# Decoder layer on one core: attention and feed-forward in one block, their first and last stages in shared rounds, engine orders rewritten

**Profiler page.** How to read it: one execution, slowest core, us unless ns; L and a number is a source line. 1 busy time by engine, 2 the same in 40 slices (tenths; PEclk the granted TensorE clock), 3 DMA queues, 4 the chain that set the end, 5 groups by cost and what they waited for, 6 DMA issues and landing times. The chain is left out here.

```text
span 370.6 us, 7092 instructions
## 1 busy us (share of the span) xinstructions
PE 307.3 (83%) x2086; PEld 208.7 (56%) x2086; DVE 287.7 (78%) x786; ACT 225.4 (61%) x506; POOL 172.0 (46%) x205
## 2 busy tenths in 40 slices
PE   3598887999999999999997525676899999998874
PEld 1244453655546555465543413545689989977762
DVE  2376568888999889888998771289899999999442
ACT  1147773886667866678685431455467767765443
POOL 2133213352443524434343431047999789798600
PEclk9989999999999999999999956689999999999999
DMA  7990000000000000000001000000000000000000
GB/s 217 255 349 5 1 2 0 16 2 15 16 15 16 2 15 17 14 16 2 17 14 30 14 1 1 0 2 0 2 1 30 16 18 28 17 16 28 30 29 29
DMA packets 13637, 12.00 MB, mean 32 GB/s; under 512 B 2000, under 2 KB 13008, under 8 KB 13600
## 3 DMA queue, kind: packets, MB, share of 16 engines
q1 hardware_dynamic: 13600, 11.56, 10.4%
HBM read 9.46 MB, written 2.10 MB: 31 GB/s over the span
## 5 line engine op out<-in xcount | busy, mean ns | idle before, releaser
L972 POOL TENSOR_TENSOR c_h<-c_h 128x512 f32<-128x512 f32 x32 | 40.0, 1273 | 6.9 <-DVE c_h L1289 6.9
L981 POOL TENSOR_TENSOR c_h<-c_h 128x512 f32<-128x512 f32 x32 | 40.0, 1272 | 0.0
L306 POOL TENSOR_TENSOR b_ev_in<-b_e_in,b_vT 128x256 f32<-128x256 f32 x16 | 13.2, 827 | 53.4 <-ACT b_e_in L428 53.4
L319 POOL TENSOR_TENSOR a_g_diag<-a_g_max,diag_mask 80x512 f32<-80x512 f32 x16 | 20.3, 1269 | 36.0 <-DVE a_g_max L778 36.0
L400 ACT ACTIVATE a_p_ts<-wide,a_less 128x128 f32<-128x128 f32 x128 | 34.7, 393 | 2.5 <-DVE a_less L762 2.4
L1163 PE MATMUL wide<-had,c_h 128*128 128x128 f32 x256 | 31.9, 278 | 2.5 <-DVE c_yo L1335 2.5
L1163 PEld LDWEIGHTS wide<-had,c_h 128*128 128x128 f32 x256 | 29.8, 192 | 4.4 <-issue 4.1
L607 PE MATMUL bank<-w_o,a_att 128*128 128x256 f32 x128 | 31.5, 390 | 0.8 <-DVE x_res L861 0.8
L1270 DVE SCALAR_TENSOR_TENSOR c_z<-wide,w_step,c_s_row 128x512 f32<-128x512 f32 x32 | 23.8, 745 | 8.4 <-PE wide L1139 7.5
L1139 PE MATMUL wide<-c_q_T,w_tern_all 128*128 128x256 bf16 x192 | 28.1, 281 | 0.9 <-DVE c_z L1270 0.6
L504 PE MATMUL bank<-w_qkv,a_xT 128*128 128x384 f32 x64 | 27.6, 558 | 1.5 <-DVE w_qkv L688 1.2
(11 more groups left out here) (156 smaller groups left out, 856.6 us busy)
## 6 DMA issues: line engine op xcount, KB each, us to landing
x_res<-in_x SPq DMA_DIRECT2D x4, 512.0 KB, 6.8
b_vT<-in_ctxT SPq DMA_DIRECT2D x16, 128.0 KB, 2.2
out<-c_yo SPq DMA_DIRECT2D x16, 128.0 KB, 1.7
w_raw_all<-in_wg SPq DMA_DIRECT2D x1, 1024.0 KB, 7.8
w_raw_all<-in_wu SPq DMA_DIRECT2D x1, 1024.0 KB, 9.8
w_raw_all<-in_wd SPq DMA_DIRECT2D x1, 1024.0 KB, 11.9
w_o_raw<-in_Wo SPq DMA_DIRECT2D x4, 128.0 KB, 6.4
w_in<-in_Wq SPq DMA_DIRECT2D x1, 256.0 KB, 3.8
```

Source lines behind the costliest of these rows:

```text
L319: nc.gpsimd.tensor_tensor(cut(g_diag[p]), spread(g_max[p][:, :], 1, REP), cut(diag_mask), ALU.mult).then_inc(A["gd"], 1)
L972: nc.gpsimd.tensor_tensor(h2[:, q, s, :], h1[:, q, :], h1[:, q + 2, :], ALU.subtract if s else ALU.add).then_inc(d_l2[q][s], 1)
L981: nc.gpsimd.tensor_tensor(h3[p][:, s, o, :], h2[:, 0, s, :], h2[:, 1, s, :], ALU.subtract if o else ALU.add).then_inc(d_l3[s], 1)
```

**Starting point.**

| what | value |
|---|---|
| time, median of 3 runs (range) | 374.42 us (373.37 to 375.66) |
| the profiled execution: its own time | 372.37 us |
| the profiled execution: its span | 370.6 us |
| busy PE, DVE, ACT, POOL | 307.3, 287.7, 225.4, 172.0 us |
| second residual of a turn (L861, x16), first and last start | 76.6 and 223.4 us |
| Hadamard product of a pair (L1118, 8 matmuls) started at 225.97 and at 251.56 us | 3.62 us and 1.89 us |

**Computes.**

```python
x = x + attn(layernorm(x), Wq, Wk, Wv, Wo, head_scales)   # softmax(q k) mixed with softmax of an outer "geo" score
x = x + wkv(k=layernorm(x), v=ctx)                        # scan over the 128 time steps
def h_bitlinear(x, w):
    return einsum('bsh,oh->bso', act_quant(fwht(x)), weight_quant(w))
h = layernorm(x)
x = x + h_bitlinear(silu(h_bitlinear(h, w_gate)) * h_bitlinear(h, w_up), w_down)
```

**Modification.** The two blocks become one. The feed-forward tiles no longer have all their own SBUF: the large ones are views of attention tiles and of the raw weights. The pipeline helper now runs both parts in one sequence of rounds; pair 0 enters its first numbered stage in round 20. PE works on turn u from stage 2 (`turn_x`) to 9 (`turn_y`) and on pair u from stage 2 to 6, so its last attention rounds are 18 to 24 and its first feed-forward rounds 22 to 24. One-time waits on attention semaphores guard tiles and banks that pass from one part to the other. On every engine the order of the operations within a round is another, and so is the stage number of many. The amount of computation is the same.

```diff
-def pipeline(eng, n, stages, peeled, body):
-    at = lambda u: (u, u % 2) if 0 <= u < n else None
-    for r in range(peeled):
-        body(*(at(r - s) for s in range(stages)))
...
+def both(stages, start, later, body):
+    at = lambda u, n: (u, u % 2) if 0 <= u < n else None
+    for r in range(start + NB // 2 + later - 1):
+        body([at(r - s, NB) for s in range(stages)], [at(r - start - s, NB // 2) for s in range(later)])
...
+            x3T = [w_o_raw[:, 2 * n:2 * n + 2, :].rearrange("p i c -> p (i c)") for n in range(2)]
+            qm = [e_g[0][:, 2 * C * n:2 * C * (n + 1)] for n in range(2)]
+            dg = [e_g[1][:, TOK * n:TOK * (n + 1)] for n in range(2)]
+            z = [p_ts[0][:, 2 * TOK * n:2 * TOK * (n + 1)] for n in range(2)]
+            sl = [p_ts[1][:, 2 * TOK * n:2 * TOK * (n + 1)] for n in range(2)]
+            h1 = w_raw_all[:, 0:NW].rearrange("p (k n) -> p k n", k=FQ)
+            qm2 = e_s
...
-            turn = hx = bank[0]
-            gate, up = wide[:, 0, 0:512], (wide[:, 0, 512:1024], bank[1][:, :])
+            f_turn = hx = wide[:, 0, 0:512]
+            gate, up = bank[0][:, :], (wide[:, 0, 512:1024], bank[1][:, :])
...
+                def ff_turn_x(u, p):
+                    if u == 0:
+                        pe.wait_ge(A["mx"], NB)
+                        pe.wait_ge(A["ps"], 8 * NB)
+                    pe.wait_ge(A["x2"], 2 * u + 2)
...
+                def ff_gates(u, p, j):
+                    if u == 0 and j == 0:
+                        pe.wait_ge(s_tern, PIECES)
+                        pe.wait_ge(A["att"], NB)
...
+                def ff_ups(u, p, j):
+                    if u == 0 and j == 1:
+                        pe.wait_ge(A["x2"], NB)
...
+                # PE, one round (each line stands under "if a[s]/f[s] is not None")
+                def body(a, f):
+                        ff_hadamard(*f[6], 1, 0)
+                        turn_y(*a[9])
+                        score(*a[4])
+                        turn_rotated(*a[3])
+                        turn_x(*a[2])
+                        turn_keys(*a[8])
+                        turn_ends(*a[3])
+                        ff_turn_q(*f[3])
+                        ff_ups(*f[4], 1)
+                        ff_turn2(*f[6], 0)
+                        ff_spread_scales(*f[3])
+                        ff_gates(*f[3], 0)
+                        ff_ups(*f[4], 2)
+                        ff_turn_x(*f[2])
+                        output(*a[7])
+                        ff_gates(*f[3], 1)
+                        ff_project_down(*f[6], 0)
+                        ff_ups(*f[4], 3)
+                        weighted(*a[5])
+                        ff_transform(*f[2])
+                        ff_turn2(*f[6], 1)
+                        project(*a[2])
+                        ff_gates(*f[3], 2)
+                        mask_geo(*a[3])
+                        ff_hadamard(*f[5], 0, 1)
+                        mask_scores(*a[3])
+                        turn_weights(*a[4])
+                        ff_hadamard(*f[5], 0, 0)
+                        sums(*a[5])
+                        score_geo(*a[3])
+                        ff_project_down(*f[6], 1)
+                        ff_ups(*f[3], 0)
+                        ff_gates(*f[3], 3)
+                        ff_hadamard(*f[5], 1, 1)
+                both(10, 20, 8, body)
```

More of the change, by code:

```diff
@@ new lines, in decoder_layer @@
+            hs = sa("c_hs", [P, TOK])
+            h1 = w_raw_all[:, 0:NW].rearrange("p (k n) -> p k n", k=FQ)
+            h2 = w_junk.rearrange("p (q s n) -> p q s n", q=2, s=2)
+            h3 = [w_raw_all[:, NW * (1 + n):NW * (2 + n)].rearrange("p (s o n) -> p s o n", s=2, o=2) for n in range(2)]
+            am2 = sa("c_am2", [P, 2])
+            fac = ph.enter_context(nc.sbuf_tensor("c_fac", [P, NB], F32))
+            r2 = sa("c_r2", [P, 2])
+            rcp2 = sa("c_rcp2", [P, 2])
+            qs2 = sa("c_qs2", [P, 2])
@@ new lines, in decoder_layer @@
+            os_ = sa("c_os", [P, 2])
+            qm2 = e_s
+            q2T = sa("c_q2T", [P, FF], BF16)
+            yo = [e_g[1][:, 2 * TOK + C * n:2 * TOK + C * (n + 1)] for n in range(2)]
+            f_turn = hx = wide[:, 0, 0:512]
+            turn_s = wide[:, 0, 0:TOK]
+            gate, up = bank[0][:, :], (wide[:, 0, 512:1024], bank[1][:, :])
+            down = [wide[:, 1 + i, 0:C] for i in range(2)]
+            names = "ssq ve rstd t x3T hx am amc rcp qs fac qm dg tq ts qT srow g u z sl hp bf".split()
@@ new lines, in decoder_layer @@
+            D = {n: sem(f"sc_{n}") for n in names}
+            each = lambda n: [sem(f"sc_{n}{i}") for i in range(2)]
+            d_had, d_am2, d_r2, d_rcp2, d_qs2, d_os, d_qm2, d_t2, d_q2T, d_dn, d_yo = (
+                each(n) for n in "had am2 r2 rcp2 qs2 os qm2 t2 q2T dn yo".split())
+            d_l2 = [each(f"l2_{q}") for q in range(2)]
+            d_l3 = each("l3_")
+            s_y = [sem(f"s_y{i}") for i in range(2)]
+            s_rn = sem("s_rn")
+            s_pre = sem("s_pre")
@@ L224, in decoder_layer @@
+            s_stp = sem("s_step")
             block = ph.enter_context(nc.Block())
@@ L263, in _ @@
                     load(u, u % 2)
+                for u in range(NP):
+                    for i in range(2):
+                        sp.wait_ge(d_yo[i], u + 1)
+                        sp.dma_start(out[2 * u + i, :, :], yo[i][:, :]).then_inc(s_y[i], 16)
+                for i in range(2):
+                    sp.wait_ge(s_y[i], 16 * NP)
             @block.gpsimd
             def _(pool):
+                nc.gpsimd.memset(round_n[:, :], -ROUND).then_inc(s_rn, 1)
                 for p in range(2):
@@ L339, in _, with ff_level2, ff_level3 @@
-                pipeline(pool, NB, 7, NB, body)
+                def ff_level2(u, p, q, s):
+                    need(pool, D["bf"], 8 * u + 4 * (q + 1))
+                    need(pool, d_l3[s], 2 * u)
+                    nc.gpsimd.tensor_tensor(h2[:, q, s, :], h1[:, q, :], h1[:, q + 2, :],
+                                            ALU.subtract if s else ALU.add).then_inc(d_l2[q][s], 1)
+                def ff_level3(u, p, s, o):
+                    need(pool, d_l2[0][s], u + 1)
+                    need(pool, d_l2[1][s], u + 1)
+                    need(pool, d_had[0], 2 * (u - 1))
+                    need(pool, d_had[1], 2 * (u - 1))
+                    nc.gpsimd.tensor_tensor(h3[p][:, s, o, :], h2[:, 0, s, :], h2[:, 1, s, :],
+                                            ALU.subtract if o else ALU.add).then_inc(d_l3[s], 1)
@@ new lines, in body @@
+                def body(a, f):
+                    if a[7] is not None:
+                        present(*a[7])
+                        history(*a[7])
+                    if a[2] is not None:
+                        diagonal(*a[2])
+                    if a[6] is not None:
+                        deviation2(*a[6])
+                    if f[4] is not None:
+                        ff_level3(*f[4], 1, 1)
+                        ff_level3(*f[4], 0, 0)
+                        ff_level3(*f[4], 1, 0)
+                        ff_level3(*f[4], 0, 1)
+                    if a[1] is not None:
+                        queries(*a[1])
+                    if f[3] is not None:
+                        ff_level2(*f[3], 0, 0)
+                        ff_level2(*f[3], 0, 1)
+                    if f[1] is not None:
+                        ff_deviation(*f[1])
+                    if f[3] is not None:
+                        ff_level2(*f[3], 1, 1)
+                    if f[1] is not None:
+                        ff_diagonals(*f[1])
+                    if f[3] is not None:
+                        ff_level2(*f[3], 1, 0)
+                    if a[1] is not None:
+                        keys(*a[1])
@@ L472, in _, with ff_rows_of_x, ff_squares @@
-                pipeline(act, NB, 7, NB, body)
+                def ff_rows_of_x(u, p):
+                    if u == 0:
+                        act.wait_ge(s_wox, REP)
+                    need(act, D["t"], u + 1)
+                    need(act, D["hx"], u - 1)
+                    nc.scalar.copy(x3T[p][:, :], f_turn[:, :]).then_inc(D["x3T"], 1)
+                def ff_squares(u, p, i):
+                    need(act, D["hx"], u + 1)
+                    need(act, D["ve"], u - 1)
+                    need(act, D["ssq"], 2 * u + i)
+                    nc.scalar.activation(sq_junk[:, 1:C], hx[:, i * C + 1:(i + 1) * C], ACT.Square,
+                                         accum_out=ssq[p][:, i:i + 1]).then_inc(D["ssq"], 1)
@@ new lines, in ff_quantised @@
+                def ff_quantised(u, p, i):
+                    if u == 0 and i == 0:
+                        act.wait_ge(A["pn"], NB)
+                        act.wait_ge(A["pd"], NB)
+                        for a in qm:
+                            nc.scalar.copy(a.rearrange("t (i c) -> t i c", i=2)[:, :, 0:1], spread(round_c[:, :], 1, 2)).then_inc(s_pre, 1)
```

(241 more changed lines are left out.)

563 lines of the change are left out of this document (109 added, 454 removed).

**Outcome.** Faster: a run takes 4.1% less time than it did.

| what | before | after |
|---|---|---|
| time, median | 373.89 us (4 runs) | 358.03 us (4 runs, 356.25 to 361.09) |
| ratio, 95% interval | | 0.9591 (0.9536 to 0.9646) |
| the profiled execution: time, span | 372.37, 370.6 us | 361.09, 359.3 us |
| pair 0's first transposition starts | 224.15 us | 211.05 us |
| pair 0's first gated product starts | 237.87 us | 224.60 us |

A forecast was written before the change was run, and what follows sets the result against it. Dependent chains, not a full engine, were taken to bound the border, and PE the full attention rounds. 374.4 - 13 (earlier pair 0) - 3 (clock) + 1.5 (interleaving, deeper pipeline) gave about 360, less 1 for orders: 359 us, 8 in 10 between 349 and 369.

The forecast's parts named there:

- the overlap at the border: Between attention and feed-forward, pair 0 starts beside the last turns instead of after them; 13 us of the border vanish.
- What bounds the border is chains, not an engine: Between 210 and 240 us, dependent operations set the end; PE is busy only about half the time.
- Pair 0's first transposition comes 13 us earlier, its first gated product near 225 us: At the border, the transposition follows turn 14's `turn_keys` in round 22; an unchanged chain of 13.7 us leads to the product.
- The last turn is finished near 224 us: At the attention part's end, the last second residual comes at about 224 us, about when pair 0's first gated product lands.
- pair 0 is hardly held up: After the border, the upward products waiting for the last second residual, about 224 us, lose hardly any time.
- A higher clock gives pair 0's chain another 2 to 4 us; interleaving costs it 1 to 2: At the border, the Hadamard product falls from 3.62 towards 1.89 us; interleaving delays both parts' chains by 1 to 2 us.
- PE has less empty time and keeps a higher clock: At the border, fuller PE should raise the granted clock from 0.54 to 0.66, for another 2 to 4 us.
- The orders in the full rounds are worth 1 us: Within the full rounds, new orders may shift time either way; a gain of a microsecond was taken.
- The way to a slower kernel, one exposed wait of 0.8 us in every full round,: Over 16 turns and 8 pairs, rewritten orders cost 19 us, ending near 378 us; slower by over 0.5% had chance 0.07.

**Why the prediction was right, and where its sum was off.**

The total was right: 359 us forecast, 358.03 measured. The main cause is the one named, the overlap at the border, where pair 0 of the feed-forward part starts 13.1 us earlier, beside the last attention turns. With all new orders kept but pair 0 three rounds later, so that no round holds both parts, the kernel took 369.88 us, 11.9 us more than the changed kernel. By the ratios the step is 0.9865 to 0.9591, some 10 us. The other terms of the sum were sized wrongly, and their errors cancelled; that the total came within 1 us is partly luck.

- *What bounds the border is chains, not an engine.* Right. Between 210 and 240 us PE was busy 15.7 of 30 us before and 22.5 after, with 53 and 108 matmuls: there was room for pair 0's work beside the last turns.
- *Pair 0's first transposition comes 13 us earlier, its first gated product near 225 us.* Right: 224.15 became 211.05 us, and 237.87 became 224.60. Counted from turn 10's second residual, the gated product came 13.7 us earlier than before, 12.5 of them due to the overlap.
- *The last turn is finished near 224 us.* Wrong: its second residual came at 231.57 us. Each engine takes its list in order. Turn 15's denominator was ready to run at 222.8 us, but stood in DVE's list behind pair 0's first gated product, which waited for PE until 224.60; its result then waited 2.1 us in PE's list behind pair 1's Hadamard product and products of pair 0. The turn took 12.3 us behind its predecessor where it had taken 5.4. The conclusion that pair 0 is hardly held up still held in effect: pair 1's first gated product followed pair 0's after 11.7 us (12.4 before).
- *A higher clock gives pair 0's chain another 2 to 4 us; interleaving costs it 1 to 2.* The cost was sized rightly, the clock was not, and it is the step that failed. The Hadamard product fell from 3.62 to 1.89 us, a gain of 1.7 where the sum had 3, and nothing else in the chain gained: the three products behind it (the transposition of the quantised rows, the scales, the first gate product) took 1.12, 1.19 and 1.06 us before and 1.09, 1.19 and 1.06 after the change, at a granted clock of 0.66 between 220 and 230 us. The interleaving took 1.4 us back: PE ran turn 15's output product (2.52 us) between pair 0's first transposition and its Hadamard product, which started 3.21 us behind the transposition instead of 1.82. So the chain from first transposition to first gated product took 13.55 us instead of 13.72, and the two terms, +3 and -1.5 in the sum, came to 0.2 us. Where pair 0 started one or three rounds later, no such product stood between, and the Hadamard product took 3.75 us; so the faster clock may itself be owed to that product. This was not tried.
- *PE has less empty time and keeps a higher clock.* In part. Between 210 and 220 us the granted clock was 0.50, the lower of the two levels (1.2 and 2.4 GHz), with PE busy 2.79 us in the kernel without overlap, and 0.84 with it busy 6.89 us in the changed one. "TensorE: Matmul & The Clock Gate" (Part 1) of the Trainium skill says that TensorE's clock is throttled by default and released by activity; these two rows agree. The busy share of such a stretch does not give the clock, though: with PE busy 8.17 of the next 10 us the changed kernel had only 0.66, and with the new attention orders alone it was 0.68 with PE busy 2.53 us between 210 and 220 us.
- *The orders in the full rounds are worth 1 us.* Too small. The kernel with all new orders but no overlap was 4.1 us below before (369.88 against 373.99, ratio 0.9865, interval 0.979 to 0.9941). The new attention orders alone, put into the kernel before, took 369.00 us, 5.0 us less, as a full turn fell from 11.48 to 10.97 us. PE's busy time in a turn stayed at 10.9 us; what went was its idle time, 0.59 us a turn before and 0.08 after. The new feed-forward orders alone took 375.53, no measurable difference (ratio 1.0025), with a full pair at 14.17 instead of 13.81 us. Part of the shorter turn comes from two DVE operations that had started while a GpSimd operation was running. In the new order the scan starts first and fell from 1215 to 660 ns, and the sum meets a shorter one and fell from 923 to 510. Moving one GpSimd product alone, in the kernel before, shortened the scan to 682 ns and the turn to 11.17 us, and gave 372.0 us in all, which does not stand clear of no change.
- *The way to a slower kernel, one exposed wait of 0.8 us in every full round,* did not occur in the attention part. In the feed-forward part it did in small: 0.35 us for each pair.

So the forecast sum of 13 + 3 - 1.5 + 1 = 15.5 us stands against some 10 to 12 us from the overlap and some 4 us from the orders. The two profiled executions, 11.3 us apart, divide without a rest: at turn 10's second residual the changed kernel was 0.4 us behind, from there to pair 0's first gated product it gained 13.7 us, and from there to the end it lost 2.0 us (134.7 instead of 132.7) with its longer pair rounds.

**What to carry to other kernels.**

Where one pipelined part drains and the next one fills, both are chains that leave the engines half empty, and starting the second in the first one's last rounds gains about the time by which its first instruction moves. The filled drain need not speed up either chain: size the gain by that shift, and set against a clock bonus what the operations that now stand in between cost (here 1.7 us gained and 1.4 lost). Look for the operation of the old part that now stands behind a waiting one of the new part in the same list. When orders change, also compare the duration of each DVE operation between the traces: one that takes twice its usual time because it starts beside a running GpSimd operation is a cost that another order can remove. It shortens the kernel only as far as the busiest engine waits for it: here DVE's two operations lost 0.97 us in a turn, and the turn 0.51.

**What the runs showed of the hardware.**

A DVE operation on two SBUF tensors stretched when it started while GpSimd worked on SBUF, and a GpSimd operation stretched when the DVE one started first. The same scan of 128x258 took 0.68 us with GpSimd idle, and 1.22 us when it started 0.24 us into a GpSimd product of 0.91 us; it ended 0.55 us behind the product. When it started 0.07 us ahead of another GpSimd product (80x512, called `diagonal` in the kernel), it took 0.66 us, and that product 1.66 us instead of 1.27. The same sum of 128x256 took 0.41 us at its shortest. It ended 0.27 to 0.29 us behind the GpSimd operation during which it had started: it took 0.92 and 1.16 us beside `diagonal`, started 0.62 and 0.40 us into it, and 0.51 us beside a product of 0.73 us. "SBUF — State Buffer" (Who interferes with whom) of the Trainium skill states that DVE and GpSimd share one pair of SBUF ports as an exclusive lock, and that a DVE instruction with two SBUF inputs contends with a GpSimd instruction that reads SBUF. The traces agree in that the later of the two ended well behind the first, the scan by nearly its own duration.

The granted clock also fell inside the attention part, in some executions. In the profiled execution of the changed kernel it was 0.94 between 60 and 120 us, with PE busy 27.64 and 28.78 of 30 us, while the kernel before had 1.00 there:

```profile
60.00:90.00 30.00, 27.64 (x172) 15.97 (x171) 24.34 (x73) 18.78 (x50) 13.73 (x17) 0.94 0.03 10
90.00:120.00 30.00, 28.78 (x192) 17.99 (x190) 25.64 (x70) 23.29 (x65) 11.36 (x14) 0.94 0.04 10
```

```profile
60.00:90.00 30.00, 26.30 (x187) 15.40 (x185) 26.45 (x72) 20.72 (x52) 11.85 (x16) 1.00 0.04 10
90.00:120.00 30.00, 28.04 (x181) 16.46 (x180) 27.72 (x74) 22.44 (x64) 12.02 (x15) 1.00 0.05 14
```

The first fence is after, the second before. In stretches of 5 us, the fall of the changed kernel was confined to two places, 0.66 between 65 and 70 us and 0.92 and 0.74 between 110 and 120, and each stood behind a pause of PE, of 2.18 us (62.36 to 64.54) and of 1.05 us (111.75 to 112.80). The pause alone does not decide it: the kernel before paused 2.19 us at 60.45 us and kept 1.00, and the kernel without overlap paused 1.04 us at 109.75 us and kept 1.00. Of the changed kernel's four executions the two with a mean granted clock of 0.966 took 356.25 and 356.38 us, those with 0.952 and 0.957 took 359.68 and 361.09. The fall fits the profiled execution: turn 4's second residual came 12.4 us behind turn 3's (10.5 before), and at 125.91 us it was still later than before (123.16), in spite of the gain of 0.5 us a turn. What makes the clock fall there was not tried.
